# Two transformer layers on one core: the stacks' memory shared with the expert slots, the last group's transfers issued by SyncE, and another order of work in layer 1

### Which function is being tuned?

```python
x  = L0_attn_X                                   # (1, 1024, 256)
xn = layernorm(x)
x  = x + attention0(xn) + ffn0(xn)               # 16 heads of 16, rotary, causal; ffn 256-1024-256 with signs of weights
xn = layernorm(x)
x  = x + attention1(xn) + moe(xn)
# attention1: 16 heads; scores = g*(qs.ks) + (1-g)*(rope(qg).rope(kg)), 64 + 64 wide, causal softmax, values of 128
# moe: softmax router over 32 experts, the top 4 of each token with renormalised weights,
#   each expert: silu(gate) * up (96 wide) of a 256 -> 192 product, then 96 -> 256;
#   and one shared expert, 512 wide, times sigmoid(x @ shared_expert_gate)
```

### What was edited?

Three parts.

**The stacks lie in the slots' memory.** `q_stack` and `k_stack` are no memories of their own any more, but views of the first 6272 of the 8192 rows of `x_slots`. Only the 1920 rows behind them are filled with zeros, by one transfer; slots that no token fills then hold old queries and keys, which no token gathers.

**SP issues the last group's transfers.** For the last two of the eight group-chunks, the four sums, the store and the spread are issued by SP; the code of the three steps is moved into a function `normalise`, and the semaphores are doubled, one set for each issuer.

**Another order in layer 1.** The five strings are new. An even and an odd head now hold three of each pair step both, where it was three and two by turns. A table `BIAS` is added to the places by which the planner chooses. The costs that it takes for a scatter and a gather are 1.3 and 1.25 in place of 1.05 and 1.0, and the lag behind a gather is 2.6.

The core of the diff:

```diff
-CLEARS = XTILES // NT
-assert XTILES == 2 * PAIRS == CLEARS * NT
+STACKED = H0 * (2 * QK_ROWS + 2) * T // D
+assert XTILES == 2 * PAIRS and STACKED % P == 0
...
-        rope_scratch = {
-            n: nc.dram_tensor(f"{n}_stack", (H0, rows, T), F32, kind="Internal").ap()
-            for n, rows in (("q", QK_ROWS), ("k", QK_ROWS + 2))}
...
+
+        flat = scratch["x_slots"].rearrange("s d -> (s d)")
+        q_size, k_size = H0 * QK_ROWS * T, H0 * (QK_ROWS + 2) * T
+        rope_scratch = {
+            "q": flat[0:q_size].rearrange("(h r t) -> h r t", h=H0, t=T),
+            "k": flat[q_size:q_size + k_size].rearrange("(h r t) -> h r t", h=H0, t=T)}
...
-                task("POOL", "sums", key, 1.5, [("out", key)], at)
+                mover = "SP" if g == NG - 1 else "POOL"
+                task(mover, "sums", key, 1.5 if g < NG - 1 else 0.3, [("out", key)], at)
                 task("DVE", "invert", key, 0.2, [("sums", key)], at)
-                task("POOL", "store", key, 0.4, [("invert", key)], at)
-                task("POOL", "spread", key, 0.4, [("store", key)] + ([("average", ((e - 2) // NC, e % NC))] if e >= 2 else []), at)
+                task(mover, "store", key, 0.4, [("invert", key)], at)
+                task(mover, "spread", key, 0.4, [("store", key)] + ([("average", ((e - 2) // NC, e % NC))] if e >= 2 else []), at)
...
+    def normalise(engine, queue, name, e):
+        last, nth = turn(e)
+        if name == "sums":
+            engine.wait_ge(mixture_out, e + 1)
+            for h in range(GH):
+                row = h * 2 * DH0 + DH0
+                queue.dma_start(sums[h * 32:(h + 1) * 32, e % 2, :],
+                                    mixture[e % 2][row:row + 1, :].rearrange("o (b q) -> o b q", b=32)
+                                    ).then_inc(summed[last], 16)
+        elif name == "store":
+            engine.wait_ge(inverted, e + 1)
+            queue.dma_start(scratch["inv"][e].rearrange("h (b q) -> (h b) q", b=32), inv[:, e % 2, :]
+                                ).then_inc(inv_stored[last], 16)
+        elif name == "spread":
+            engine.wait_ge(inv_stored[last], 16 * (nth + 1))
+            if e >= 2:
+                engine.wait_ge(averaged, e - 1)
+            queue.dma_start(inv_wide[e % 2],
+                                scratch["inv"][e].rearrange("h (o q) -> h o q", o=1).to_broadcast([GH, 2 * DH0, CH])
+                                ).then_inc(widened[last], 16)
 
     with nc.Block() as block:
...
-            for n in range(CLEARS):
-                nc.gpsimd.dma_start(slots[n], d["zeros"].rearrange("p (o d) -> p o d", o=1).to_broadcast([P, NT, D])
-                                    ).then_inc(early["cleared"], 16)
+            slots = scratch["x_slots"][STACKED:, :].rearrange("(p r) d -> p r d", p=P)
+            nc.gpsimd.dma_start(slots, d["zeros"].rearrange("p (o d) -> p o d", o=1).to_broadcast(
+                [P, XTILES - STACKED // P, D])).then_inc(early["cleared"], 16)
...
-    ODD = "T S H X T X G S pv G out S T H qk S qk S qk pv T T out S Y S v v T T out T qk out Y v v S"
-    FIRST = "S out rank sg sg pv S T T S T sg sg sg so so T T S sg T qk out S out T qk sg qk S sg so T S S pv qk out so"
-    SECOND = "T T sg S pv S S S S T T so sg sg sg v qk sg so sg so S so T out v sg T qk sg pv S S T out qk T qk out out v v"
-    LAST = "pv S pv S S T T out S T T S S T T T T out out out"
+    EVEN = "H G T S S X qk G S S Y T H T Y pv qk S X T T qk T pv G H X S qk out S out T S out Y T out"
+    ODD = "H S T S G T T X X H G T v S v S qk qk Y qk T pv X S out S T pv H T T out Y Y qk S G out out v S v"
+    FIRST = "S rank sg sg S T S sg S T out S pv sg out S T T so pv out T out sg so S sg qk T sg T qk qk sg qk S so T so"
+    SECOND = "pv T sg S S T qk S T T so sg so T sg sg S S v so sg v T qk T sg S sg so pv sg out S S qk out qk out v out T v"
+    LAST = "T S T out out out T S S S T T T pv out T pv S T S"
     ROUTE_TIME = [1.0, 1.4, 1.6, 1.6, 0.7, 1.3, 1.3, 0.5, 0.6, 0.5, 0.4, 0.2, 0.5, 1.3, 1.3, 0.2, 1.0, 0.5]
...
+    BIAS = {'hlo': -24, 'soadd': 0, 'ew_lo': -4, 'sin': -6, 'max': 3, 'xhi': -21, 'gather': -3,
...
         for n in range(scatters):
-            task("POOL", "scatter", (n,), 1.05, [("xn", ()), ("route", (self.WHOLE,))], first + 1.2 * n)
+            task("POOL", "scatter", (n,), 1.3, [("xn", ()), ("route", (self.WHOLE,))], first + 1.2 * n)
...
             j = n // TOPK
-            task("POOL", "gather", (n,), 1.0, ([("ystore", (pairs - 1 - a,)) for a in range(2)] if n == 0 else [])
+            task("POOL", "gather", (n,), 1.25, ([("ystore", (pairs - 1 - a,)) for a in range(2)] if n == 0 else [])
...
-                    found.append((ready, place, key, time))
+                    found.append((ready, place + self.BIAS.get(name, 0), key, time))
...
     def lag(self, before, engine):
         other = self.tasks[before][0]
+        if before[0] == "gather":
+            return 2.6
         return 0.0 if other == engine else self.LAG.get(other, self.OTHER_LAG)
```

More of the change, by code:

```diff
@@ L617, in attend_layer0, with turn @@
     scored_T, exped, mixed = sem("scored_T"), sem("exped"), sem("mixed")
-    mixture_out, summed, inverted, inv_stored, widened = (
-        sem(n) for n in ("mixture_out", "summed", "inverted", "inv_stored", "widened"))
+    mixture_out, inverted = sem("mixture_out"), sem("inverted")
+    summed, inv_stored, widened = (
+        [sem(f"{n}_by_{mover}") for mover in ("pool", "sp")] for n in ("summed", "inv_stored", "widened"))
+    def turn(e):
+        last = e // NC == NG - 1
+        return last, e - (NG - 1) * NC if last else e
     averaged, heads_hi_done, heads_lo_done = sem("averaged"), sem("heads_hi_done"), sem("heads_lo_done")
@@ L633, in _ @@
         def _(sp):
-            for name, (p,) in plan.order["SP"]:
+            for name, at in plan.order["SP"]:
+                if name not in ("rows", "load"):
+                    normalise(sp, nc.sync, name, at[0] * NC + at[1])
+                    continue
+                p = at[0]
                 if name == "rows":
@@ L650, in _ @@
                 e = g * NC + c
-                if name == "sums":
-                    pool.wait_ge(mixture_out, e + 1)
-                    for h in range(GH):
-                        row = h * 2 * DH0 + DH0
-                        nc.gpsimd.dma_start(sums[h * 32:(h + 1) * 32, e % 2, :],
-                                            mixture[e % 2][row:row + 1, :].rearrange("o (b q) -> o b q", b=32)
-                                            ).then_inc(summed, 16)
-                elif name == "store":
-                    pool.wait_ge(inverted, e + 1)
-                    nc.gpsimd.dma_start(scratch["inv"][e].rearrange("h (b q) -> (h b) q", b=32), inv[:, e % 2, :]
-                                        ).then_inc(inv_stored, 16)
-                elif name == "spread":
-                    pool.wait_ge(inv_stored, 16 * (e + 1))
-                    if e >= 2:
-                        pool.wait_ge(averaged, e - 1)
-                    nc.gpsimd.dma_start(inv_wide[e % 2],
-                                        scratch["inv"][e].rearrange("h (o q) -> h o q", o=1).to_broadcast([GH, 2 * DH0, CH])
-                                        ).then_inc(widened, 16)
+                if name != "low":
+                    normalise(pool, nc.gpsimd, name, e)
                 else:
@@ L725, in _ @@
                     e = at[0] * NC + at[1]
-                    dve.wait_ge(summed, GH * 16 * (e + 1))
+                    last, nth = turn(e)
+                    dve.wait_ge(summed[last], GH * 16 * (nth + 1))
                     nc.vector.reciprocal(inv[:, e % 2, :], sums[:, e % 2, :]).then_inc(inverted, 1)
@@ L729, in _ @@
                     e = at[0] * NC + at[1]
-                    dve.wait_ge(widened, 16 * (e + 1))
+                    last, nth = turn(e)
+                    dve.wait_ge(widened[last], 16 * (nth + 1))
                     nc.vector.tensor_tensor(mixture[e % 2], mixture[e % 2], inv_wide[e % 2], ALU.mult
@@ L958 @@
     WINDOW = 24
+    BIAS = {'hlo': -24, 'soadd': 0, 'ew_lo': -4, 'sin': -6, 'max': 3, 'xhi': -21, 'gather': -3, 'shid': -28, 'hhi': 8, 'qkw_lo': -10, 'rope': -2, 'pvhi': -14, 'sgate': 7, 'smul': 3, 'gtanh': -50, 'qklo': -6, 'exp': 6, 'gate': 4, 'vlo': -20, 'yout': -8, 'swap': -9, 'oadd': -17, 'ow_hi': 19, 'route': 4, 'vw_lo': 12, 'combine': 5, 'shlo': -48, 'vw_hi': -2, 'ew_hi': -4, 'cos': -9, 'vhi': -5, 'scatter': 6, 'qkhi': 9, 'norm': -44, 'xlo': -36, 'inv': -8, 'ow_lo': 5, 'thi': -4, 'pvlo': -27, 'stanh': -49, 'qkw_hi': -7}
     FREED_BY = {"qk": "cos", "v": "vlo", "pv": "pvlo", "out": "oadd", "so": "soadd", "X": "xlo", "G": "gate", "H": "hlo",
@@ L1876, in _ @@
                         pool.wait_ge(route_step, SLOT_STEP + 1)
-                        pool.wait_ge(early["cleared"], CLEARS * 16)
+                        pool.wait_ge(early["cleared"], 16)
```

2 lines of the change are left out of this document (removed).

### What did one profiled run look like?

One profiled execution on the slowest core, in us unless ns is written; L12 is line 12 of the kernel. 1 busy time (PEld: TensorE's weight loads), 2 busy tenths in 40 slices (PEclk: granted clock), 3 DMA queues, 4 the chain that ended last, 5 costly groups with the idle time before them and its releaser, 6 DMA issues.

```text
span 1048.3 us, 16612 instructions
## 1 busy us (share of the span) xinstructions
PE 867.3 (83%) x5736; PEld 685.7 (65%) x5736; DVE 688.9 (66%) x1249; ACT 567.2 (54%) x1142; POOL 557.1 (53%) x520
## 2 busy tenths in 40 slices
PE   3797977897263888898998999999999899899865
PEld 2694533442252767686887887888788788789644
DVE  5687755650155757568777777777677677687585
ACT  3231654454112545457667667677577576576541
POOL 2430021122404479858665665665675666666575
PEclk9896697676586889999999999999999999999988
DMA  6640122100293121223312322322322222321123
GB/s 235 213 120 2 33 60 58 53 13 23 73 320 117 39 93 46 76 68 113 111 48 82 108 78 81 98 89 71 92 83 94 91 72 86 91 82 41 46 66 111
DMA packets 53091, 91.08 MB, mean 87 GB/s; under 512 B 8801, under 2 KB 32097, under 8 KB 52737
## 3 DMA queue, kind: packets, MB, share of 16 engines
q1 hardware_dynamic: 44304, 71.00, 22.0%
q0 software_dynamic: 8704, 19.03, 5.7%
HBM read 68.75 MB, written 29.56 MB: 94 GB/s over the span
## 4 chain that ended last, share of the span: by engine, by line
PE 35%; DVE 14%; POOL 8%; issue 6%; ACT 5%; DMA 1%; SPq 0%; DVEq 0%; POOLq 0%; ACTq 0%
PE bank L1979 7%; PE bank L1937 6%; PE bank L1903 6%; PE bank L1967 4%; PE bank L1913 4%; PE bank L1949 4%; DVE d_rot L1727 3%; POOL x_slots L1878 2%; PE bank L2033 2%; POOL d_swap L1840 2%; ACT d_swap L1517 1%; DVE d_pT_lo L1707 1%; ACT d_swap L1514 1%; POOL d_room_f L1888 1%; DVE d_neg_max L1696 1%
## 5 line engine op out<-in xcount | busy, mean ns | idle before, releaser
L1834 POOL TENSOR_SCALAR d_probs<-d_probs,d_row_inv 128x1024 f32<-128x1024 f32 (+7 forms) x128 | 99.4, 780 | 71.2 <-DVE d_row_inv L1701 70.0
L1826 POOL TENSOR_TENSOR d_room_r<-d_room_f,d_room_r 128x640 fp32r<-128x640 f32 (+1 forms) x66 | 105.5, 1611 | 34.7 <-ACT d_room_r L1453 34.7
L1493 ACT ACTIVATE d_probs<-bank,d_neg_max 128x1024 f32<-128x1024 f32 (+7 forms) x128 | 95.5, 746 | 27.0 <-DVE d_neg_max L1696 26.2
L691 ACT ACTIVATE b_probsT<-bank 128x512 f32<-128x512 f32 x140 | 76.3, 595 | 61.2 <-PE bank L740 33.1
L1500 ACT CAST d_pT_hi<-bank 128x512 fp32r<-128x512 f32 x192 | 87.8, 483 | 39.7 <-PE bank L1949 38.2
L1707 DVE TENSOR_TENSOR d_pT_lo<-bank,d_pT_hi 128x512 fp32r<-128x512 f32 x192 | 101.7, 548 | 6.8 <-ACT d_pT_hi L1500 1.8
L713 DVE TENSOR_REDUCE b_maxes<-bank 128x2 f32<-128x1024 f32 (+2 forms) x96 | 88.1, 952 | 26.4 <-PE bank L742 14.1
L1949 PE MATMUL bank<-ident,d_probs 128*128 128x128 f32 x576 | 91.7, 282 | 16.2 <-DVE d_pT_lo L1707 15.3
L1696 DVE TENSOR_REDUCE d_neg_max<-bank 128x1 f32<-128x1024 f32 (+7 forms) x128 | 95.5, 750 | 9.2 <-PE bank L1940 4.6
L1840 POOL TENSOR_TENSOR d_swap<-d_swap,d_sin 128x512 f32<-128x512 f32 x64 | 82.5, 1290 | 26.9 <-ACT d_swap L1514 21.3
L1949 PEld LDWEIGHTS bank<-ident,d_probs 128*128 128x128 f32 x576 | 66.8, 144 | 26.2 <-issue 17.1
(11 more groups left out here) (260 smaller groups left out, 2517.7 us busy)
## 6 DMA issues: line engine op xcount, KB each, us to landing
d_room_f<-in_ew SPq DMA_DIRECT2D x64, 320.0 KB, 3.0
x_slots<-in_zeros POOLq DMA_DIRECT2D x8, 1024.0 KB, 18.0
d_room_f<-x_slots SPq DMA_DIRECT2D x32, 256.0 KB, 2.8
y_slots<-d_room_f SPq DMA_DIRECT2D x32, 256.0 KB, 2.1
qk_raw<-in_w_qk SPq DMA_DIRECT2D x16, 256.0 KB, 2.7
q_stack<-a_part_hi SPq DMA_DIRECT2D x4, 512.0 KB, 5.4
k_stack<-a_part_hi SPq DMA_DIRECT2D x4, 512.0 KB, 5.1
d_vw_raw<-in_w_v SPq DMA_DIRECT2D x8, 256.0 KB, 3.0
```

The lines of the kernel that those rows point to most:

```text
L1493: nc.scalar.activation(probs[s % NP_][:, 0:width(s)], score_bank(g, width(s)), ACT.Exp, bias=neg_max[:, col(h, s)], accum_out=row_sum[:, c ...
L1826: nc.gpsimd.tensor_tensor(dst, src, hi.bitcast(F32), ALU.subtract).then_inc(finished, 1)
L1834: nc.gpsimd.tensor_scalar(probs[s % NP_][:, 0:width(s)], probs[s % NP_][:, 0:width(s)], row_inv[:, col(h, s)], 1.0, ALU.mult, ALU.mult).th ...
```

### What were the times without the change?

| | us |
|---|---|
| runs | 1048.1, 1053.88, 1056.98 |
| median | 1053.88 |
| the profiled execution, its time | 1050.09 |
| its span | 1048.3 |
| PE busy | 867.3 (83%) |
| DVE busy | 688.9 (66%) |
| ACT busy | 567.2 (54%) |
| POOL busy | 557.1 (53%) |

### Faster or slower?

New time over old: 0.9883, so faster.

The changed kernel takes 1042.03 us in the median of four runs (1036.06 to 1042.76) against 1054.62 for the kernel before, a ratio of 0.9883 (95% interval 0.9836 to 0.9929): faster by 0.7 to 1.6%. A second comparison gave 0.9882 (0.9845 to 0.9918). The forecast was 1043.

The account below looks back on a forecast made before the run. PE was taken to bound heads 4 to 12, but not the end from head 13. 911.8 − 3.7 − 0.3 − 1.0 + 15.6 = 922.4, + 119 + 1.8 = 1043.2; forecast 1043, its own range 1036 to 1050, wider range 1026 to 1058.

Parts of the forecast that it names:

- Zeros, −3.7: Joint before layer 1: fewer zeros let the x_normed store land before DVE ends, cutting DVE's wait by 3.7 us.
- SP's transfers, −0.3: End of layer 0's attention: last group's sums cost 0.6 us more on SP, the spread 0.9 less; net −0.3.
- The estimated 1.2 us: Last group's chain: possible further saving over three hops from SyncE's earlier first byte, named but left out of the sum.
- DRAIN, −1.0: POOL's closing DRAIN after layer 0's attention: 12 fewer transfers at 0.083 us each shorten it by 1.0 us.
- Pairs, +15.6 before head 13: Layer 1 before head 13: 4.6 expert pairs move forward, 14.4 us of PE work, lengthening that part by 15.6 us.
- What makes a head loose: Layer 1 heads: three-pair heads were read as looser (head 12, PE share 0.90) than two-pair ones (head 13, 0.964).
- From head 13 to the end, 119: Layer 1's end: moving pairs and gathers earlier shortens it from 136.5 to 119 us.
- Both routes: Two estimates from head 13 to the end: PE's remaining work gave 118.3 us, POOL's work plus head 15 gave 119.3.
- POOL as the bound by its own work: Heads 13 and 14: in-order POOL, with gathers ahead of normalisations, sets the pace; whole 1060.4 us, chance 0.15.
- My third rival: The slower case, POOL bounding heads 13 and 14: 93.8 us there, whole between 1056 and 1070, chance 0.15.

Follow-up runs that it names:

- e9: The changed kernel run once more, unaltered, beside a version with steered DVE and POOL orders: 1038.19 us, ratio 0.9882 to the kernel before.
- e5: The changed kernel with DVE's 32 weighted adds of gathered rows replaced by reductions, leaving the experts' part out of the result: 1026.76 us, ratio 0.9763.

### Why was the prediction right, point by point?

The time and its sign came out (faster had a chance of 0.43, within 1% one of 0.49). But two of the terms were off by about as much, in opposite directions, and cancelled: that part is luck.

- *Zeros, −3.7*: right, mechanism and size. DVE's wait fell by 3.81, and alone the step gave 4.4 (0.6 to 8.2). Only the side number was wrong: the last zeros landed at 294.6, not 291.
- *SP's transfers, −0.3*: −0.08 by the chain. The sums cost 2.43 (I had 2.6), but the spread takes 5.4 from issue to use on SP and not 4.3; there the step was mis-sized by 1.1. In the stretch 271.5 to 273.0 it moves at 91 GB/s with a DMA share of 0.23, about a quarter of the engines, as it was on POOL (0.25). That agrees with the Trainium skill (DMA: Bandwidth & Descriptors, "Why a DMA increments its semaphore by 16 and not by 1"), which has the same number of engines for either queue. The estimated 1.2 us that the Trainium skill's same page ("Specifications") would give for three hops does not show as a whole: from its issue to that of the spread the store is 0.56 shorter, 1.43 us against 1.99, and the other two hops are longer. What I did not see is the 1.2 us that PE saves in the next block. In the eight profiled executions with the transfers on SP, DVE ends its work there 29.6 to 30.0 us behind POOL's closing DRAIN, in the three without them 30.8 to 31.0; so it comes with this step, and why was not followed.
- *DRAIN, −1.0*: right, 4.0 to 3.0, in all eight profiled executions with the step.
- *Pairs, +15.6 before head 13*: too dear by 6.2. Head 13 opens at 916.2 where the sum has 922.4. First, a pair was priced too high. With each matmul counted at the median time from its start to the next one's, by its shape, the pairs that left the stretch behind that opening come to 12.4 us and not 14.4, or 2.7 a pair; the 3.14 added up pieces of the chain and of the timeline that contain more than that time (1.56 for 1.34 of `G`, 0.39 for 0.22 of `H`). With 0.3 us of other work that came in instead, 12.1 left. Second, only 9.0 of it went to heads 4 to 12, most of the rest, two units of values, ahead of head 0's first tile. Third, the 9.0 raised PE's busy time there by 4.8 alone, as its granted clock over heads 4 to 12 was 1.00 and not 0.98. That third part belongs to the execution, not to the kernel. In e9, the same kernel, these heads were granted 0.98, and PE's busy time is 8.6 above the kernel before:

```profile
537.90:917.90 380.00, 352.21 (x2322) 307.28 (x2322) 280.07 (x527) 258.42 (x545) 253.38 (x217) 0.98 0.30 90
```

  From the start of layer 1 to head 13 it is 596.4 us before, 605.6 in the changed kernel and 609.1 in e9: +9.2 or +12.7, where I had +15.6.
- *What makes a head loose*: heads 4 to 12 hold three pairs each now and run at 0.926, as before, so three pairs do not do it. Head 12 has 0.93, head 11 0.917:

```profile
832.30:878.80 46.50, 42.62 (x278) 36.48 (x278) 34.40 (x65) 32.14 (x66) 32.22 (x27) 1.00 0.35 99
```

  My reading of the kernel before was wrong here. By the lines of PE in the two stretches, the 48 products of a value projection (L1967) stand in head 12, the "looser" one, and none in head 13; and of the gate and up products (L2033) head 12 has 24, two pairs, and head 13 has 36, three.
- *From head 13 to the end, 119*: 123.8, so I had 4.8 too few; e9 gives 123.8 again. Both routes missed what holds heads 13 and 14. POOL's share is 0.735, not 0.79, and a gather costs it 1.0 us, near the 0.95 I took; but DVE's 20 adds there take 21.3 us in place of 9.7, and with reductions in their place these heads are 10.7 shorter (e5). Head 15 was better than forecast, 38.4 against 42.4.
- *Rivals*: POOL as the bound by its own work is excluded by the shares. My third rival came closest in place, with the wrong mechanism: POOL costs heads 13 and 14 time not by lateness but by holding DVE.

So 922.4 + 119 and 916.2 + 123.8 differ by 1.4 us. For layer 1 as a whole the sum has 731.0 us, and the two profiled executions of the changed kernel took 729.4 and 733.0. The sum was better than its parts.

### What carries over to other kernels?

A step that is moved into another engine's busy stretch can grow there: before moving one, look in the trace for the same operation's longest instances and what ran beside them (here 1.58 us beside 0.485, in the kernel before). Price a step by the time from the start of its first instruction to the start of the next step's: one transpose of 128x128 shows as 0.27 us here, while the next starts 0.11 later. And where executions differ by a per cent, split a stage into PE's busy and idle time before explaining a difference. Three executions of one order varied by 4.2 (old) and 4.6 (new) in busy time and by 3.2 and 1.0 in idle time, so an idle difference under 3 says nothing here.
